# A four-layer attention and FFN kernel on one core: the two passes of norms ahead of the last attention are shared by ScalarE, GpSimd and VectorE, and a scale and shift move into the copy of the turned inputs

## The chip, the cores and the metric

The kernel runs on one core of a Trainium2 chip. The metric is the device time of one execution in microseconds, the median of the runs shown. TensorE is written PE (its weight loads PEld), VectorE DVE, ScalarE ACT, GpSimd POOL, SyncE SP.

## What is computed

The input x has 64 batches of 128 tokens with 128 features. Four layers follow one another, each an attention over a context and then an FFN, both on a layer norm of x and added back to x. The part that matters here is the last layer's FFN. It is itself a small transformer block over the normalised stream:

```python
x = x + _L3_ffn_ref(_layernorm(x, axis=-1), ...)      # hidden_states = _layernorm(x)
...
ln1 = _ln(hidden_states, ln1_weight, ln1_bias)        # a second norm, with scale and shift
qkv = (ln1 @ qkv_weight.T)...                         # 16 heads, 8 key/value heads, causal
hidden_after_attn = hidden_states + attn_out @ proj_weight.T
# then a norm, a router, and the top 2 of 8 experts
```

So ahead of this last (fifth) attention every one of the 64 batches is normalised twice in a row: once without weights (`hidden_states`, kept because it is added again later), and once more with `ln1_weight` and `ln1_bias` per feature. The sequences of this attention run across the batches: one pair of sequences is two token positions by 64 batches, so the tokens have to be regrouped.

## The kernel before, in words

All five engines run programs written out by hand, held together by counting semaphores. The stages are attention 0, a Hadamard FFN, attention 1, a convolution FFN, attention 2, an expert FFN, attention 3, `hidden_in` (the two passes of norms), attention 4, and `moe`. DVE ends each stage by counting up `stage_go`, on which the other engines wait.

**Data.** x, `h_all` and `xT_all` (a view of `xw`) are SBUF tensors of 128 tokens by 64 batches by 128 features. `rstd` and `nmr` hold, for each token and batch, the reciprocal deviation and minus the mean times it, so that a norm of one batch is one instruction with two operands per partition: `rstd * x + nmr`.

**hidden_in, first pass.** After attention 3 DVE finishes the statistics of x (`finish_stats(8)`), and counts up to `GO["ln1"]`. ACT then writes `h_all` from x, 64 ACTIVATE (L1086, eight in a turn of a loop). DVE runs one bn_stats per batch on it (L1213), each behind `h_ready`.

**hidden_in, second pass.** `finish_stats(9)` is a chain of small DVE instructions with one square root on ACT, and ends with nmr at L1199 (`GO["ln1b"]`). ACT then writes `xT_all` from `h_all`, 64 ACTIVATE again (also L1086). After every four, DVE multiplies by `rows[:, 0]`, the weight along the features (L1586), and adds `rows[:, 1]`, the bias (L1588), 128x512 each. SP loads these two rows at `GO["ln1"]`.

**Regrouping.** SP stores `xT_all` to `u_dram` in four quarters of 16 batches, 1 MB each (L430), each when DVE has finished it (`u_made`). When all four have landed (`u_out` at 64), SP loads the input of the attention item by item from `u_dram` into `xn` (L332).

**Attention 4.** It has 64 items of 128 rows, two token positions by 64 batches each. PE turns `xn` (L489), so that the features lie along the partitions; ACT copies the turned tile from PSUM into `xcT` (`copy_turned`, L914); PE projects it to queries, keys and values (L506, L501, L498). The loop is software pipelined: in one turn the engines work on items i-2 to i+2. In the order of ACT's turn: scale_q (L919), copy_max (L925), copy_out (L930), exps half 0 (L940), copy_turned, exps half 1, copy_values (L935). In the order of DVE's turn: divide (L1338, L1340), keys (L1287), maxima of groups 0 and 1 (L1306), add_out (for this attention a copy into `y_sb`, L1359, behind `xcT_ready` of item i+2, because both use one PSUM bank), values_in (L1297, behind `pv_ready`), maxima of groups 2 and 3, max_parts (L1324, L1326). PE waits for `x_done` and `vpad_ready` before it projects item i+2.

POOL has nothing to do in `hidden_in` and attention 4. Its next work is `deal` in `moe`.

Of the kernel before, what the change touches and what calls it, by code (L numbers as in the profile page):

```python
# [37 lines left out]
P = 128  # L38
NB = 64
# [24 lines left out]
_ORDER = [0, 10, 1, 11, 2, 12, 3, "ln1", "ln1b", 4, 13, "end"]  # L64
GO = {s: k + 1 for k, s in enumerate(_ORDER)}

W_IN = {0: 32, 1: 64, 2: 96, 3: 128, "ln1": 144, 4: 176, "ln2": 192}
G0 = 2 * NE * FC


def build(nc, d, out):

    with ExitStack() as ctx:
        def sb(name, shape, dt=F32):
            return ctx.enter_context(nc.sbuf_tensor(name, shape, dt))
# [20 lines left out]
        onesb = sb("onesb", [P, P], BF16)  # L96
        selb = sb("selb", [P, HG, P], BF16)
        wm = sb("wm", [P, 4, P])
        cols = sb("cols", [P, 10])
        qbias = sb("qbias", [P, 5])  # L100
        rows = sb("rows", [P, 2, P])
        stats = sb("stats", [P, NB, 6])
# [95 lines left out]
            biasf_ready bias_ready bleft_ready bias2_ready bias3_ready a_ready max_ready mparts_ready mT_out mT_ready b_ready e_ready pv_ready pvs_ready tr_ready oT_out oT_ready rec_ready eps_ready  # L198
            o_ready wo_ready xbo_ready x_done
            f_nrm f_o f_scale q0_step scaled qx_step qh_step f_xn f_T f_xT f_mm f_q f_qT f_qTs f_out f_act f_up f_gelu f_down f_acc f_cp f_back f_backT  # L200
            f_lg f_copied h_ready un_ready hn_ready hn_scaled u_made y_added x_added x_in0 x_in1 dist_in0 dist_in1 dist_in2 dist_in3 blank_ready cleared dealt slot_in0 slot_in1 slot_in2 slot_in3 z_out0 z_out1 z_out2 z_out3 z_in0 z_in1 z_in2 z_in3 m_T m_xg m_pick m_y routed x_final h_scaled tiny_ready pool_step route_dve route_pe route_act ffn2_done sp_step""".split()
        S = {n: ctx.enter_context(nc.semaphore(n)) for n in names}


# [14 lines left out]
        def nth(name, s, i, k=1, n=1):  # L219

            return (USES[name].index(s) * NB + i) * n + k
# [5 lines left out]
        def bc(ap, n):  # L227

            return ap.unsqueeze(1).to_broadcast([ap.shape[0], n, ap.shape[1]])
# [14 lines left out]
        def num(I):  # L244
            return 2 * I[0] + I[1]
# [7 lines left out]
        def at4(tensor, t):  # L253

            if isinstance(t, int):
                return tensor[:, 4 * t:4 * t + 4, :]
            return tensor[:, bass.ds(4 * t, 4), :]
# [24 lines left out]


        N_CONSTS, N_WEIGHTS = 6, 9

        @block.sync
        def _(sp):
# [135 lines left out]
                             d["L3_W2"][e].rearrange("(c p) n -> p c n", p=P)).then_inc(S["moe_w_in"], 16)  # L423

            sp.wait_ge(S["stage_go"], GO["ln1"])
            sp.dma_start(rows[:], d["rows"][5].unsqueeze(0).to_broadcast([P, 2, P])).then_inc(S["stage_w_in"], 16)
            for c in range(4):
                sp.wait_ge(S["u_made"], NB // 16 * (c + 1))
                part = slice(c * NB // 4, (c + 1) * NB // 4)
                sp.dma_start(u_dram[part].rearrange("s b n -> b s n"), xT_all[:, part, :]).then_inc(S["u_out"], 16)  # L430
            attention(4)
# [470 lines left out]
        def _(act):  # L902
# [5 lines left out]
            def attention(s):  # L908
                nk = nkeys(s)

                def copy_turned(I):
                    t, j = I
                    act.wait_ge(S["T_ready"], nth("T_ready", s, num(I)))
                    act.copy(xcT[:, j, :], front[:, 0:P]).then_inc(S["xcT_ready"], 1)  # L914

                def scale_q(I):
                    t, j = I
                    act.wait_ge(S["proj_ready"], nth("proj_ready", s, num(I)))
                    act.activation(qs[:, j, :], front[:, 0:P], ACT.Identity, bias=qbias[:, s:s + 1],  # L919
                                   scale=QSCALE[s]).then_inc(S["q_ready"], 1)  # L920

                def copy_max(I):
                    t, j = I
                    act.wait_ge(S["mT_out"], nth("mT_out", s, num(I)))
                    act.copy(mT[:, j, :], mT_ps).then_inc(S["mT_ready"], 1)  # L925

                def copy_out(I):
                    t, j = I
                    act.wait_ge(S["oT_out"], nth("oT_out", s, num(I)))
                    act.copy(oT[:, j, :], oT_ps).then_inc(S["oT_ready"], 1)  # L930

                def copy_values(I):
                    t, j = I
                    act.wait_ge(S["pv_ready"], nth("pv_ready", s, num(I)))
                    act.copy(pv_sb[:, j, :], pv_ps).then_inc(S["pvs_ready"], 1)  # L935

                def exps(I, c):
                    t, j = I
                    act.wait_ge(S["b_ready"], nth("b_ready", s, num(I)))
                    act.activation(ex[0:nk, j, c * 1024:(c + 1) * 1024], b_ps[c][0:nk, :], ACT.Exp  # L940
                                   ).then_inc(S["e_ready"], 1)

                def norm_in(I, wait=True):

                    t, j = I
                    if s == 4:
                        return
                    if wait:
                        act.wait_ge(S["T_ready"], nth("T_ready", s, num(I) - 2))
                    act.activation(xn[:, j, :], at(x, num(I)), ACT.Identity, bias=col(nmr, num(I)),  # L950
                                   scale=col(rstd, num(I))).then_inc(S["xn_ready"], 1)

                def body(I, has):
                    if has(1):
                        scale_q(item(I, 1))
                    if has(0):
                        copy_max(I)
                    if has(-2) and s != 3:
                        copy_out(item(I, -2))
                    if has(0):  # L960
                        exps(I, 0)
                    if has(2):
                        copy_turned(item(I, 2))
                    if has(0):
                        exps(I, 1)
                    if has(-1):
                        copy_values(item(I, -1))
                    if has(3):
                        norm_in(item(I, 3))

                act.wait_ge(S["stage_go"], GO[s])
                norm_in((0, 0), False)
                norm_in((0, 1), False)
                copy_turned((0, 0))
                norm_in((1, 0))
                scale_q((0, 0))
                copy_turned((0, 1))
                steps(act, body)

# [99 lines left out]

            def hidden_in():  # L1080

                def norm(dst, src, done):
                    with act.Fori(0, NB // 8) as t:
                        for j in range(8):
                            i = 8 * t + j
                            act.activation(at(dst, i), at(src, i), ACT.Identity, bias=col(nmr, i),  # L1086
                                           scale=col(rstd, i)).then_inc(S[done], 1)

                act.wait_ge(S["stage_go"], GO["ln1"])
                norm(h_all, x, "h_ready")  # L1090
                sqrt_stats(9)
                act.wait_ge(S["stage_go"], GO["ln1b"])
                norm(xT_all, h_all, "un_ready")

            def moe():
                copy = turned(13, lambda t, j: work[:, j, 0:P])
# [60 lines left out]
        def _(dve):  # L1157
# [414 lines left out]
            def hidden_in():  # L1572

                with dve.Fori(0, NB // 8) as t:
                    for j in range(8):
                        dve.wait_ge(S["h_ready"], 8 * t + j + 1)
                        bn(8 * t + j, h_all).then_inc(S["dve_step"], 1)
                chain[0] += NB
                dve.wait_ge(S["dve_step"], chain[0])
                finish_stats(9)  # L1580
                dve.wait_ge(S["stage_w_in"], W_IN["ln1"])
                L = Loop(NB // 4, 1)
                with dve.Fori(0, NB // 4) as t:
                    L.turn(t)
                    dve.wait_ge(S["un_ready"], 4 * t + 4)
                    L.mark(dve.tensor_tensor(at4(xT_all, t), at4(xT_all, t), bc(rows[:, 0, :], 4), ALU.mult))  # L1586
                    L.hold()
                    dve.tensor_tensor(at4(xT_all, t), at4(xT_all, t), bc(rows[:, 1, :], 4), ALU.add  # L1588
                                      ).then_inc(S["u_made"], 1)
                    L.end()  # L1590
                dve.wait_ge(S["u_made"], NB // 4)
                link_go(dve.memset(sm[:, 9:10], 0.0))

            def moe():
# [155 lines left out]
        def _(pool):  # L1750
            def settled():

                pool.sem_inc(S["pool_step"], 1)
# [60 lines left out]
            def expert_back():  # L1814
                for half in range(2):
                    pool.wait_ge(S["f_acc"], NE * (half + 1))
                    with pool.Fori(half * NB // 8, (half + 1) * NB // 8) as t:
                        for j in range(4):
                            pool.wait_ge(S["f_back"], 4 * t + j + 1)
                            settled()  # L1820
                            pool.tensor_copy(work[:, j, 0:P], at(h_all, 4 * t + j)).then_inc(S["f_cp"], 1)

            def blanks():

                pool.wait_ge(S["stage_go"], GO[10])
                pool.memset(zeros, 0.0).then_inc(S["blank_ready"], 1)
                settled()
                pool.memset(xw[:, 0:4, 0:ROW - 1], 0.0)
                pool.memset(xw[:, 0:4, ROW - 1:ROW], FAR).then_inc(S["blank_ready"], 1)
# [28 lines left out]
            pool.wait_ge(S["stage_go"], GO[12] + 1)  # L1858
            pool.sem_inc(S["ffn2_done"], 1)
            attention(3)  # L1860
            attention(4)
            deal()
            hand_back()
# [77 lines left out]
```

## Time and profile before

| what | value |
|---|---|
| median of 3 runs | 3376.16 us (3375.64 to 3383.22) |
| profiled execution, its own time | 3387.81 us |
| its span in the profile | 3385.8 us |
| busy in the span | PE 81%, DVE 64%, ACT 46%, POOL 22% |
| chain that ended last | PE 54%, DVE 17%, issue 11%, SP queue 6%, DMA 5%, POOL 4%, ACT 2% |

The span is what the profiler recorded from the first to the last instruction; the execution's own time has 2.0 us around it. All places in time below are microseconds from the start of this span. Busy shares are means over ten stages with different limits, so they say little about the 64 us between attention 3 and attention 4.

### The profile page before, as it was taken

What the parts mean: (1) busy time and instruction counts of PE and PEld (TensorE: products, weight loads), DVE (VectorE), ACT (ScalarE), POOL (GpSimd) and SP (SyncE); (2) the same over time, 40 slices, a digit from 0 to 9 for tenths busy, and PEclk for the clock granted to TensorE, in tenths of its full rate; (3) what the DMA queues carried; (4) which work ended last, traced back from release to release, by engine and by line L of the source; (5) the groups of instructions that cost most, each with busy time, mean ns of one, the idle gap of its engine ahead of it and who ended that gap; (6) DMA issues with size and microseconds to landing.
All of it is one profiled execution on the core that took longest, in us unless ns stands there. A gap on an engine that the chain in (4) does not pass through costs nothing.

```text
span 3385.8 us, 123504 instructions
## 1 busy us (share of the span) xinstructions
PE 2735.7 (81%) x46829; PEld 1890.6 (56%) x46829; DVE 2155.1 (64%) x6318; ACT 1558.6 (46%) x3530; POOL 738.3 (22%) x999
## 2 busy tenths in 40 slices
PE   2888887599998998899989699995599994319994
PEld 1666665477775444677754366663366663207773
DVE  5666666877776777677772477777677775612223
ACT  3444445355554333555554155556555553303331
POOL 1222230033331000000000233331000001764553
PEclk9999997599998999899989799997699995559997
DMA  7222234022223000000000011112200002112214
GB/s 207 70 68 70 68 72 153 16 48 51 51 51 122 1 0 0 16 10 10 10 7 0 9 22 20 20 20 60 66 21 21 22 22 66 52 42 72 65 44 161
DMA packets 247825, 161.41 MB, mean 48 GB/s; under 512 B 135893, under 2 KB 221819, under 8 KB 246663
## 3 DMA queue, kind: packets, MB, share of 16 engines
q1 hardware_dynamic: 238470, 145.67, 16.8%
q0 software_dynamic: 9216, 13.88, 1.2%
q8 instruction: 89, 1.46, 0.2%
q14 instruction: 50, 0.40, 0.0%
HBM read 107.89 MB, written 56.82 MB: 49 GB/s over the span
## 4 chain that ended last, share of the span: by engine, by line
PE 54%; DVE 17%; issue 11%; SPq 6%; DMA 5%; POOL 4%; ACT 2%; ACTq 0%; DVEq 0%; POOLq 0%
PE ps L585 8%; PE ps L524 6%; DVE negmax L1306 6%; PE ps L730 5%; PE ps L533 5%; PE ps L862 4%; PE ps L852 4%; DMA ffb<-b_dram 4%; POOL slots L1838 3%; PE ps L605 3%; PE ps L571 3%; PE ps L506 3%; DVE qk L1340 2%; SPq L361 2%; PE ps L600 2%
## 5 line engine op out<-in xcount | busy, mean ns | idle before, releaser
L1306 DVE TENSOR_REDUCE negmax<-ps 128x4 f32<-128x480 f32 (+1 forms) x1280 | 790.3, 659 | 324.4 <-PE ps L533 308.0
L940 ACT ACTIVATE ex<-ps 120x1024 f32<-120x1024 f32 (+1 forms) x640 | 659.9, 1033 | 240.0 <-PE ps L571 239.9
L1789 POOL TENSOR_SCALAR ffb<-ffb 128x480 bf16<-128x480 int32 (+1 forms) x128 | 232.5, 1816 | 619.9 <-PE ps L571 478.0
L561 PE MATMUL ps<-qk 32*120 32x128 f32 (+1 forms) x10240 | 362.2, 280 | 0.0
L585 PE MATMUL ps<-ex,vpad 120*32 120x128 f32 (+1 forms) x10240 | 355.1, 280 | 2.3 <-issue 1.4
L925 ACT COPY mT<-ps 128x128 bf16<-128x128 bf16 x320 | 85.2, 266 | 583.2 <-PE ps L539 583.2
L561 PEld LDWEIGHTS ps<-qk 32*120 32x120 f32 (+1 forms) x10240 | 316.7, 186 | 0.0
L585 PEld LDWEIGHTS ps<-ex,vpad 120*32 120x32 f32 (+1 forms) x10240 | 265.9, 111 | 57.3 <-issue 53.8
L1838 POOL DMA_INDIRECT slots<-xw,slot_of x128 | 132.1, 1032 | 582.4 <-DVEq L1684 540.9
L533 PE MATMUL ps<-qk 32*128 32x480 bf16 (+1 forms) x1280 | 252.8, 389 | 2.3 <-DVE qk L1287 1.7
L1287 DVE SCALAR_TENSOR_TENSOR qk<-ps,cols,cpack 128x480 f32<-128x480 f32 (+1 forms) x320 | 228.7, 715 | 40.0 <-ACT qk L919 40.0
L1797 POOL TENSOR_TENSOR x<-x,rows 128x128 f32 (+1 forms) x192 | 87.2, 455 | 672.7 <-ACT xn L950 357.8
L1126 ACT ACTIVATE ex<-ps 128x512 f32<-128x512 f32 x160 | 95.5, 597 | 279.1 <-PE ps L852 279.1
L524 PE MATMUL ps<-ffb,identb 32*32 32x480 bf16 x3072 | 155.3, 380 | 82.2 <-DMA ffb<-b_dram 67.5
L1848 POOL DMA_INDIRECT z<-h_all,z_row x160 | 155.7, 973 | 156.6 <-DVE pick_c L1700 109.3
L571 PE MATMUL ps<-mT,selb 32*120 32x128 bf16 (+1 forms) x5120 | 183.9, 223 | 1.8 <-ACT mT L925 1.8
L730 PE MATMUL ps<-h_all,xqT 128*128 128x512 f32 x384 | 184.4, 617 | 0.0
L489 PE MATMUL ps<-cpack,xn 128*128 128x128 f32 x320 | 89.9, 281 | 110.9 <-DMA xn<-u_dram 68.4
L919 ACT ACTIVATE qk<-ps,qbias 128x128 f32<-128x128 f32 x320 | 117.6, 368 | 114.7 <-PE ps L501 113.2
L1715 DVE TENSOR_TENSOR h_all<-ps,pick_c 128x512 f32<-128x512 f32 x40 | 27.7, 692 | 218.7 <-PE ps L862 218.7
L498 PE MATMUL ps<-xcT,wm 128*128 128x128 f32 x640 | 160.7, 334 | 2.5 <-ACT xcT L914 1.8
L862 PEld LDWEIGHTS ps<-w_sb,ex 128*128 128x128 f32 x1280 | 149.1, 192 | 18.7 <-issue 18.7
(242 smaller groups left out, 5065.1 us busy)
## 6 DMA issues: line engine op xcount, KB each, us to landing
ffb<-b_dram SPq DMA_DIRECT2D x256, 90.0 KB, 2.4
ctxT<-in_ctxT SPq DMA_DIRECT2D x256, 60.0 KB, 1.8
ffb<-in_mask SPq DMA_DIRECT2D x256, 60.0 KB, 2.0
slots<-xw SPq DMA_DIRECT2D x1, 10560.0 KB, 31.0
h_all<-slots SPq DMA_DIRECT2D x40, 264.0 KB, 2.8
z<-xw SPq DMA_DIRECT2D x1, 8192.0 KB, 24.5
b_dram<-bparts SPq DMA_DIRECT2D x64, 90.0 KB, 1.9
w_sb<-in_L_W SPq DMA_DIRECT2D x2, 2048.0 KB, 10.2
```

What stands on the lines that cost most here:

```text
L524: pe.matmul(a_ps[c][32 * m:32 * m + 32, 0:HG * nk], identb[of, of], bc(bias4(j)[of, m, :], HG), start=True, stop=False, skip_group_check=True)
L533: pe.matmul(a_ps[c][:, 0:HG * nk], high(qs[of, j, :]), high(kblk[of, j, 0:HG * nk]), start=False, stop=True, skip_group_check=True).then_i ...
L561: pe.matmul(bank(g)[:, k * P:(k + 1) * P], kblk[of, j, k * nk:(k + 1) * nk], qs[of, j, :], start=False, stop=False, skip_group_check=True)
L571: mm = pe.matmul(bank(g)[:, k * P:(k + 1) * P], selb[of, k, 0:nk], mT[of, j, :], start=False, stop=True, skip_group_check=True)
L585: mm = pe.matmul(pv_ps[of, b * P:(b + 1) * P], vpad[0:nk, j, 2 * k + b, of], ex[0:nk, j, h * P:(h + 1) * P], start=b == 0 and k == 0, stop ...
L730: mm = pe.matmul(ps[:, j, :], xqT[:, j, tap:tap + P], wconv[:, tap, :], start=False, stop=tap == 2)
L862: mm = pe.matmul(ps[:, 4 + g % 2, r * P:(r + 1) * P], hid[:, g % 2, c, r * P:(r + 1) * P], w2_sb[:, e, c, :], start=c == 0, stop=c == FC - 1)
L940: act.activation(ex[0:nk, j, c * 1024:(c + 1) * 1024], b_ps[c][0:nk, :], ACT.Exp).then_inc(S["e_ready"], 1)
L1287: dve.scalar_tensor_tensor(kblk[:, j, 0:HG * nk].rearrange("p (a n) -> p a n", a=HG), bc(front[:, P:P + nk], HG), cols[:, 2 * s + 1:2 * s ...
L1306: dve.tensor_reduce(negmax[:, j, HG * g:HG * g + HG], a_ps[g % 2][:, 0:HG * nk].rearrange("p (a n) -> p a n", a=HG), AX.X, ALU.max, negate ...
L1789: pool.tensor_scalar(mask4[:, j, :, :].rearrange("p c n -> p (c n)"), raw[:, j, :, :].rearrange("p c n -> p (c n)"), 0.0, MASKED, ALU.is_e ...
L1838: pool.indirect_dma_start(slots, bass.IndirectOffsetOnAxis(slot_of[:, c, i:i + 1], 0), xw[:, i, :], None, bounds_check=NE * CAP - 1, oob_i ...
```

## The change

The first pass goes to two engines: in each turn of eight batches POOL writes batches 0 and 1 of `h_all` with a `tensor_scalar` (multiply, add, two operands per partition), ACT the other six. DVE takes its statistics in the order 2 to 7, then 0 and 1. The second pass goes to two engines as well: ACT writes batches 0 to 2 of each turn, DVE the other five with a `tensor_scalar`. DVE's two passes over the tile for scale and shift are gone, and so is the load of the two rows. Scale and shift now stand in two more columns of `cols`, and are applied in `copy_turned` of attention 4, where the features lie along the partitions. SP's stores wait for both engines' counters.

```diff
-W_IN = {0: 32, 1: 64, 2: 96, 3: 128, "ln1": 144, 4: 176, "ln2": 192}
+W_IN = {0: 32, 1: 64, 2: 96, 3: 128, 4: 160, "ln2": 176}
...
-        cols = sb("cols", [P, 10])
+        cols = sb("cols", [P, 12])
...
+        NORM_POOL, NORM_ACT = 2, 3
...
             sp.wait_ge(S["stage_go"], GO["ln1"])
-            sp.dma_start(rows[:], d["rows"][5].unsqueeze(0).to_broadcast([P, 2, P])).then_inc(S["stage_w_in"], 16)
             for c in range(4):
-                sp.wait_ge(S["u_made"], NB // 16 * (c + 1))
+                sp.wait_ge(S["un_ready"], 2 * NORM_ACT * (c + 1))
+                sp.sem_inc(S["sp_step"], 1)
+                sp.wait_ge(S["u_made"], 2 * (8 - NORM_ACT) * (c + 1))
...
                     act.wait_ge(S["T_ready"], nth("T_ready", s, num(I)))
+                    if s == 4:
+                        act.activation(xcT[:, j, :], front[:, 0:P], ACT.Identity, bias=cols[:, 11:12],
+                                       scale=cols[:, 10:11]).then_inc(S["xcT_ready"], 1)
+                        return
                     act.copy(xcT[:, j, :], front[:, 0:P]).then_inc(S["xcT_ready"], 1)
...
-                def norm(dst, src, done):
+                def norm(dst, src, done, some):
                     with act.Fori(0, NB // 8) as t:
-                        for j in range(8):
+                        for j in some:
...
-                norm(h_all, x, "h_ready")
+                norm(h_all, x, "h_ready", range(NORM_POOL, 8))
...
-                norm(xT_all, h_all, "un_ready")
+                norm(xT_all, h_all, "un_ready", range(NORM_ACT))
...
                 with dve.Fori(0, NB // 8) as t:
-                    for j in range(8):
-                        dve.wait_ge(S["h_ready"], 8 * t + j + 1)
+                    for j in list(range(NORM_POOL, 8)) + list(range(NORM_POOL)):
+                        if j < NORM_POOL:
+                            dve.wait_ge(S["hp_ready"], NORM_POOL * t + j + 1)
+                        else:
+                            dve.wait_ge(S["h_ready"], (8 - NORM_POOL) * t + j - NORM_POOL + 1)
                         bn(8 * t + j, h_all).then_inc(S["dve_step"], 1)
...
-                dve.wait_ge(S["stage_w_in"], W_IN["ln1"])
-                L = Loop(NB // 4, 1)
-                with dve.Fori(0, NB // 4) as t:
-                    L.turn(t)
-                    dve.wait_ge(S["un_ready"], 4 * t + 4)
-                    L.mark(dve.tensor_tensor(at4(xT_all, t), at4(xT_all, t), bc(rows[:, 0, :], 4), ALU.mult))
-                    L.hold()
-                    dve.tensor_tensor(at4(xT_all, t), at4(xT_all, t), bc(rows[:, 1, :], 4), ALU.add
-                                      ).then_inc(S["u_made"], 1)
-                    L.end()
-                dve.wait_ge(S["u_made"], NB // 4)
+                with dve.Fori(0, NB // 8) as t:
+                    for j in range(NORM_ACT, 8):
+                        normalise(at(xT_all, 8 * t + j), 8 * t + j, h_all).then_inc(S["u_made"], 1)
+                dve.wait_ge(S["u_made"], (8 - NORM_ACT) * NB // 8)
...
+            def hidden_in():
+
+                pool.wait_ge(S["stage_go"], GO["ln1"])
+                settled()
+                for t in range(NB // 8):
+                    for j in range(NORM_POOL):
+                        i = 8 * t + j
+                        pool.tensor_scalar(at(h_all, i), at(x, i), col(rstd, i), col(nmr, i), ALU.mult, ALU.add
+                                           ).then_inc(S["hp_ready"], 1)
...
             attention(3)
+            hidden_in()
             attention(4)
```

## Rows read from the trace of the kernel before

**Rows 1.** Busy time by stretch, attention 3's end to attention 4.

```profile
core 0: us, PE busy (x) PEld busy (x) DVE busy (x) ACT busy (x) POOL busy (x), PEclk, DMA share, GB/s
2336.00:2366.00 30.00, 0.00 (x0) 0.00 (x0) 21.81 (x77) 25.18 (x66) 0.00 (x0) 0.50 0.02 5
2366.00:2396.00 30.00, 0.00 (x0) 0.00 (x0) 24.34 (x41) 24.99 (x65) 0.00 (x0) 0.50 0.35 105
...
2440.00:2780.00 340.00, 328.08 (x7153) 232.90 (x7141) 257.40 (x611) 174.67 (x386) 0.00 (x0) 1.00 0.09 22
```

**Rows 2.** Chain that ended last, between the passes and attention 4: start, us.

```profile
2395.38 5.80 DMA u_dram<-xw
...
2401.81 2.12 DMA xn<-u_dram
...
2404.06 0.46 PE ps L489
```

**Rows 3.** Timeline of ACT and DVE in both passes: start, us, engine.

```profile
2340.68 15.49 ACT L1086 ACTIVATE h_all<-x,nmr,rstd  x40 [1.61 <-DVE nmr L1199]
...
2359.54 5.86 ACT L1086 ACTIVATE h_all<-x,nmr,rstd  x15
...
2363.03 2.84 DVE L1213 BATCH_NORM_STATS2 stats<-h_all  x8 [0.24 <-issue]
...
2368.51 0.23 DVE L1199 SCALAR_TENSOR_TENSOR nmr<-t,rstd 128x64 f32<-128x64 f32 x1
2369.06 24.73 ACT L1086 ACTIVATE xw<-h_all,nmr,rstd  x64 [1.24 <-DVE nmr L1199]
...
2394.66 0.69 DVE L1588 TENSOR_TENSOR xw<-xw,rows 128x512 f32 x1
```

**Rows 4.** Timeline, narrow windows: two neighbouring bn_stats in one turn's start.

```profile
2347.66 0.29 DVE L1213 BATCH_NORM_STATS2 stats<-h_all  x1 [0.25 <-issue]
...
2347.90 0.29 DVE L1213 BATCH_NORM_STATS2 stats<-h_all  x1
```

**Rows 5.** Instructions of one Pool line each: duration ns min/median/max.

```profile
L1797 POOL TENSOR_TENSOR x<-x,rows x192: 450/455/462, 65.5 to 1737.8; 128x128 f32 x168, 128x128 f32<-128x128 f32 x24
...
L1821 POOL COPY qk<-h_all x64: 291/296/297, 1844.9 to 1926.1; 128x128 f32 x64
...
L1789 POOL TENSOR_SCALAR ffb<-ffb x128: 1815/1816/1840, 667.4 to 2317.3; 128x480 bf16<-128x480 int32 x64, 128x480 bf16<-128x480 uint8 x64
```

**Rows 6.** Timeline of DVE, expert FFN: norms in a loop's turn, then written out.

```profile
1765.43 1.36 DVE L1209 TENSOR_SCALAR xn<-x,rstd,nmr 128x128 f32 x4 [0.41 <-DVE nmr L1199]
...
1766.99 1.33 DVE L1209 TENSOR_SCALAR xn<-x,rstd,nmr 128x128 f32 x4 [0.20 <-PE ps L777]
...
1777.55 1.12 DVE L1209 TENSOR_SCALAR xn<-x,rstd,nmr 128x128 f32<-128x128 f32 x4 [0.23 <-PE ps L777]
```

**Rows 7.** DMA rate while the first store runs, 2376 to 2384, slices of 0.2 us.

```profile
GB/s 0 0 0 0 0 0 0 0 0 115 317 292 294 305 294 297 287 307 289 300 289 294 307 294 294 287 292 87 0 0 0 0 0 0 0 0 0 0 0 0
```

**Rows 8.** ACT's copies and activations, attention 4 (first two), first pass (third).

```profile
L914 ACT COPY xcT<-ps 128x128 f32<-128x128 f32 x55 | 14.3, 259 | 0.0
...
L919 ACT ACTIVATE qk<-ps,qbias 128x128 f32<-128x128 f32 x56 | 20.6, 368 | 40.4 <-PE ps L501 40.4
...
L1086 ACT ACTIVATE h_all<-x,nmr,rstd x64 | 24.7, 480 | 1.6 <-DVE nmr L1199 1.6
```

**Rows 9.** Timeline of one turn of attention 4, in part.

```profile
2603.86 0.26 ACT L914 COPY xcT<-ps 128x128 f32<-128x128 f32 x1
...
2604.23 0.29 DVE L1359 COPY y_sb<-ps 128x128 f32<-128x128 f32 x1 [0.27 <-ACT xcT L914]
...
2604.71 0.29 DVE L1297 TENSOR_TENSOR vpad<-ps,rows 128x128 f32<-128x128 f32 x1 [0.18 <-PE ps L585]
...
2605.34 1.29 DVE L1306 TENSOR_REDUCE negmax<-ps 128x4 f32<-128x512 f32 x2 [0.34 <-PE ps L533]
...
2607.61 0.14 PEld L600 LDWEIGHTS ps<-cpack,qk 128*128 128x128 f32 x1 [0.32 <-DVE qk L1340]
```

More of the change, by code:

```diff
@@ L200, in build @@
             f_nrm f_o f_scale q0_step scaled qx_step qh_step f_xn f_T f_xT f_mm f_q f_qT f_qTs f_out f_act f_up f_gelu f_down f_acc f_cp f_back f_backT
-            f_lg f_copied h_ready un_ready hn_ready hn_scaled u_made y_added x_added x_in0 x_in1 dist_in0 dist_in1 dist_in2 dist_in3 blank_ready cleared dealt slot_in0 slot_in1 slot_in2 slot_in3 z_out0 z_out1 z_out2 z_out3 z_in0 z_in1 z_in2 z_in3 m_T m_xg m_pick m_y routed x_final h_scaled tiny_ready pool_step route_dve route_pe route_act ffn2_done sp_step""".split()
+            f_lg f_copied h_ready hp_ready un_ready hn_ready hn_scaled u_made y_added x_added x_in0 x_in1 dist_in0 dist_in1 dist_in2 dist_in3 blank_ready cleared dealt slot_in0 slot_in1 slot_in2 slot_in3 z_out0 z_out1 z_out2 z_out3 z_in0 z_in1 z_in2 z_in3 m_T m_xg m_pick m_y routed x_final h_scaled tiny_ready pool_step route_dve route_pe route_act ffn2_done sp_step""".split()
         S = {n: ctx.enter_context(nc.semaphore(n)) for n in names}
@@ L1915 @@
                      a["L3_xattn_bq"], a["L3_xattn_bk"], zr, zr], axis=1)[by_slot]
+    cols = np.concatenate([cols, a["L3_ffn_ln1_weight"][:, None], a["L3_ffn_ln1_bias"][:, None]], axis=1)
     rows = np.stack([np.stack(v) for v in (
```

## The prediction

> **What bounds the kernel now.** I read the views in this order: the page's slices, for the stage; then busy time by stretch; then the chain that ended last in that stretch; then the timelines of the two engines in it. In the first the reader is to see a hole: from 2336 to 2396 PE has no instruction at all, its granted clock is 0.50, and POOL has none either, while ACT and DVE are each busy for some 22 to 25 of every 30 us [rows 1]. So this stretch is bound by ACT and DVE, and everything behind it waits: the chain goes from the last DVE instruction through the last store (5.80 us) and the first load of the attention (2.12 us) to PE's first transpose at 2404.06 [rows 2]. A microsecond less in the passes is a microsecond less in the whole, as long as stores and loads behind them keep their length. In attention 4, on the other hand, PE is busy for 328.08 of 340 us at a granted clock of 1.00 [rows 1]; there ACT has room, and an ACT instruction costs something only where somebody waits for it.
>
> Within the passes, ACT issues 40 norms in 15.49 us, each 0.48 long: (15.49 - 0.48)/39 = 0.385 us apart [rows 3, 8]. The first pass ends with ACT at 2365.40 and with DVE's last bn_stats at 2365.87; nmr of the second norm is there at 2368.74, and the second pass ends at 2394.66 + 0.69 = 2395.35 [rows 3]. DVE follows ACT in both passes: in a turn the first two bn_stats, for which the data were there, start 0.24 us apart [rows 4], far below ACT's 0.385.
>
> **First pass.** ACT keeps 48 of 64 norms: 47 x 0.385 + 0.48 = 18.6 us from 2340.68, so its last one ends at 2359.25. DVE finishes 0.47 us behind ACT's last now (2365.40 to 2365.87), and has POOL's two batches of the last turn behind that: 2359.25 + 0.47 + 2 x 0.24 = 2360.2. Can DVE keep up? Its turn is eight bn_stats, 7 x 0.24 + 0.29, and 0.25 between turns [rows 4]: 2.22 us against ACT's 6 x 0.385 = 2.31. It can, barely. Saved: 2365.87 - 2360.2 = 5.7 us. If the new waits make DVE's distance 0.30, the turn is 2.64 and DVE ends about 2341.4 (0.7 after ACT's first start, an estimate) + 8 x 2.64 - 0.25 = 2362.3, saving 3.6; this is the lower bound that I keep, since rows 4 show the same kind of wait.
>
> POOL's 16 instructions run beside this. No row shows a POOL tensor_scalar on 128x128 float32 with two operands per partition. Nearest: the copy at 0.296 (one input) and the tensor_tensor at 0.455 (two inputs), both 128x128; the tensor_scalar takes 1.816 for 128x480 with a conversion from integer, 0.48 if all of it scaled with the columns [rows 5]. I take 0.5 us, nearest the last; the ends are 0.30 and 1.82. POOL is hidden as long as two fit in ACT's turn of 2.31, so up to 1.15 us each. Above that the pass ends at 2340.7 + 16 d + 0.5, d being its price; at 1.82 that is 2370.3, 4.4 us later than before. Behind POOL's instructions on its own queue stands only attention 4's empty body and then `deal`, hundreds of microseconds later. DVE's wait for POOL holds its next turn of statistics; ACT runs on regardless.
>
> One rule speaks against this split. Rows 5 show POOL's 192 tensor_tensor all within 450 to 462 ns, from 65.5 to 1737.8, on an execution in which DVE is busy for 64% of the span: no stretching. The Trainium skill, GPSIMD Engine Reference, section Key points, says that POOL shares its SBUF interfaces with VectorE and contends with DVE instructions in a two-port mode or with two SBUF inputs. bn_stats has one input, and I find no row of it that contends; DVE's tensor_scalar comes only in the second pass, when POOL is done. If they took turns all the same, DVE's turn would be 2.22 + 2 x 0.5 = 3.22 us, and the first pass would end near 2366.9 instead of 2365.87. That is a rival below.
>
> **Between the passes** finish_stats is unchanged: 2365.87 to 2368.74 is 2.87 us [rows 3].
>
> **Second pass.** ACT has 24 norms, 24 x 0.385 = 9.2 us, and is no longer the bound. DVE has 40. Its norm in the expert FFN is the same instruction: in a loop four take 1.33, in the written-out form 1.12, each about 0.345 long [rows 6]; so the distance is (1.33 - 0.345)/3 = 0.33 with three operands addressed by a register, and 0.26 with none. That is 0.023 for each such operand; the new one has four, which makes 0.35 (estimate from these rows). A turn of five is 4 x 0.35 + 0.345 + 0.25 for the turn itself [rows 4] = 2.0; eight are 16.0 less the last gap, 15.7. It starts 0.41 us after nmr, as in rows 6: 16.1 us from nmr to the last norm. Before, it was 2395.35 - 2368.74 = 26.6. Saved: 10.5 us. The bounds are 0.33 and 0.42 (each addressed operand costing twice that and more): turns of 1.9 and 2.3, 15.4 and 18.2 us, saved 11.2 and 8.4. The 32 tensor_tensor that go (0.69 each, 22 us of DVE) are paid for in this sum: they were beside ACT, except for the last pair.
>
> **Stores.** A quarter is two turns, so every 4.0 us a store of 1.05 MB is issued; it moves at some 295 GB/s for 3.6 us [rows 7]. They do not pile up; were DVE faster than 1.8 us a turn, they would. The last one keeps its 5.80 us, because the loads of `wm` and `rows` for attention 4 are issued behind it as before. SP's added wait for `un_ready` is over long before that for `u_made`. The load of the rows that goes was issued at the start of the first pass and nobody waited for it: 0.
>
> **Attention 4.** copy_turned takes 0.26 now. With a bias per partition an ACTIVATE from PSUM takes 0.37, and one from SBUF with bias and scale per partition 0.48 [rows 8]: the new one lies between, I take 0.48, so +0.22 (bounds +0.11 and +0.26). Who waits for it: DVE's copy into `y_sb` starts 0.11 us after the copy ends, and ends at 2604.52; values_in starts at 2604.71 behind PE, and ends at 2605.00; the maxima start at 2605.34 behind PE [rows 9]. So `y_sb` may slip 0.19 and values_in 0.34 more before the maxima do, about 0.5 together. PE projects behind `vpad_ready` and then has 0.32 of waiting at L600 in this turn. ACT's own second exps slips by 0.22, and copy_values behind it; by_row follows later still. I cost it at nothing in 62 turns because of this cover; without it, it would be 64 x 0.22 = 14 us. For the first two items it lies on the way: +0.4.
>
> **Sum.** 5.7 + 10.5 - 0.4 = 15.8 us saved. Of the profiled execution, 3387.81, that leaves 3372.0. Its time lies 11.7 above the median; the saving is a difference within it, so I take it from the median: 3376.16 - 15.8 = 3360.4 us. What a measurement of this kernel can tell from no change is 0.3%, 10.1 us.
>
> **The rivals.**
> 1. POOL's instruction is dear. At 1.82 us the first pass loses 4.4 instead of gaining 5.7: 10.1 - 4.4 = 5.7 saved, 3370.5. For it: the only tensor_scalar of POOL in the trace; against it: that one has 3.75 times the columns. Chance 0.05.
> 2. Slower than before. Same place, but the price beyond all rows: the first pass has to lose more than the 10.1 that the rest saves, so 2341.2 + 16 d - 2365.87 > 10.1, d above 2.2 us; above 2.8 us it is slower by more than 0.3%, and at 3.0 the time is 3389. For it only that two operands per partition are nowhere to be seen on POOL. Chance 0.03; with what may disturb attention 4 beyond rival 4, 0.05.
> 3. POOL and DVE take turns at SBUF: the first pass ends 1.0 later than before, 10.1 - 1.0 = 9.1 saved, 3367.1. Chance 0.05.
> 4. The longer copy is not hidden, and each turn of attention 4 grows by 0.22: 16.2 - 14.1 = 2.1 saved, 3374.1, no change that can be told. For it: DVE waits for this very copy in nearly every turn [rows 9]. Against: the 0.5 us behind it. It would be slower only if a turn grew by more than 0.25. Chance 0.08.
>
> My forecast has 0.77. Its own range is 3356 to 3365: 17 us or more if DVE's distance is 0.33, 12 if both it and the statistics are at their slow ends. The range to 8 in 10 or more reaches to rivals 3 and 1: 3355 to 3371, which leaves out rivals 2 and 4. Faster by over 0.3% is most of the forecast, less the slow corner of it where both bounds meet or the runs scatter (they span 7.6 us before): 0.77. Within 0.3%: rivals 1, 3, 4: 0.18. Slower: 0.05.
>
> **What would show it.** POOL: 16 instructions of about 0.5 us in the first pass, and no wait of L1213 for them. First pass: 48 ACTIVATE of `h_all` 0.385 apart, DVE's last bn_stats 19.8 us after nmr (25.5 now). Second pass: DVE's 40 tensor_scalar about 0.35 apart, ACT done in 9 to 10 us, from nmr to the last norm 16.1. Then store 5.8 and load 2.1 as before. Attention 4: copy_turned at 0.48, the maxima still right behind PE's L533. Wrong it would be if DVE's distance in the second pass were above 0.5 (register work for four addressed operands), or if L1359 pushed the maxima.

## The result, and the profile after

The changed kernel takes 3368.87 us (median of 7 runs, 3361.4 to 3369.77), the kernel before 3376.66 (7 runs, 3375.64 to 3385.82). The ratio is 0.9963, with a 95% interval of 0.995 to 0.9977: 0.4% faster. The forecast was 3360.4 in a range of 3355 to 3371, and faster. In the stretch that the change touches, 14.3 us are saved; the medians show 7.8. Both numbers are explained below.

Timeline of the changed kernel through both passes (start, us, engine, line, what, idle before it and what ended it), in part:

```profile
2336.39 0.23 DVE L1205 SCALAR_TENSOR_TENSOR nmr<-t,rstd 128x64 f32<-128x64 f32 x1
2336.92 6.88 POOL L1832 TENSOR_SCALAR h_all<-x,rstd,nmr 128x128 f32<-128x128 f32 x16 [20.80 <-DVE nmr L1205]
2336.95 18.57 ACT L1092 ACTIVATE h_all<-x,nmr,rstd  x48 [1.63 <-DVE nmr L1205]
...
2354.76 2.46 DVE L1219 BATCH_NORM_STATS2 stats<-h_all  x8 [0.32 <-ACT h_all L1092]
2357.54 2.46 DVE L1219 BATCH_NORM_STATS2 stats<-h_all  x8 [0.32 <-issue]
...
2362.64 0.22 DVE L1205 SCALAR_TENSOR_TENSOR nmr<-t,rstd 128x64 f32<-128x64 f32 x1
2363.19 9.35 ACT L1092 ACTIVATE xw<-h_all,nmr,rstd  x24 [1.24 <-DVE nmr L1205]
2363.29 1.46 DVE L1215 TENSOR_SCALAR xw<-h_all,rstd,nmr  x5 [0.43 <-DVE nmr L1205]
...
2375.01 1.45 DVE L1215 TENSOR_SCALAR xw<-h_all,rstd,nmr  x5 [0.22 <-issue]
```

POOL is done after 6.9 us of the first pass, one norm every 0.43 us, and ACT is done at 2355.52. But DVE's last bn_stats ends at 2360.00, 4.5 us behind ACT. Before, it ended 0.47 behind ACT [rows 3]. A turn of eight bn_stats takes it 2.78 us, from 2354.76 to 2357.54. In the second pass the five norms of a turn take 1.45 us and the last one alone 0.35, so they are (1.45 - 0.35)/4 = 0.275 apart.

The chain that ended last, behind the second pass, against [rows 2]:

```profile
2376.48 6.70 DMA u_dram<-xw
...
2383.81 2.07 DMA xn<-u_dram
...
2386.02 0.46 PE ps L491
```

The whole stretch, from the first nmr's end to PE's first transpose, is 2386.02 - 2336.62 = 49.4 us, against 2404.06 - 2340.36 = 63.7. I use this length for the experiments, because it comes out alike to a tenth of a microsecond where the code is the same, while whole executions scatter. Its parts (rounded; the last row lies behind the stretch):

| part, us | before | after | forecast |
|---|---|---|---|
| first nmr to last bn_stats | 25.5 | 23.4 | 19.8 |
| last bn_stats to second nmr | 2.9 | 2.9 | 2.9 |
| second nmr to last norm | 26.6 | 13.6 | 16.1 |
| last norm to PE, with store and load | 8.7 | 9.6 | 8.7 |
| sum | 63.7 | 49.4 | 47.5 |
| PE's start to attention 4's last `y_sb` | 410.5 | 410.4 | 410.9 |

### The profile page after: what moved, and what is told of

The parts are those of the page before. It is cut to its first block, busy times and chain, and to the rows that moved or that the text cites. A ratio compares the mean times of both kernels' runs of the same rounds, so it can differ in the third digit from the quotient of the medians.

```text
span 3367.5 us, 123435 instructions
## 1 busy us (share of the span) xinstructions
PE 2733.8 (81%) x46829; PEld 1887.4 (56%) x46829; DVE 2146.6 (64%) x6326; ACT 1547.2 (46%) x3474; POOL 743.8 (22%) x1015
## 4 chain that ended last, share of the span: by engine, by line
PE 54%; DVE 17%; issue 11%; SPq 6%; DMA 5%; POOL 4%; ACT 2%; DVEq 1%; ACTq 0%; POOLq 0%
PE ps L587 8%; PE ps L526 6%; DVE negmax L1312 6%; PE ps L732 5%; PE ps L535 5%; PE ps L864 4%; PE ps L854 4%; DMA ffb<-b_dram 4%; POOL slots L1850 4%; PE ps L607 3%; PE ps L573 3%; PE ps L508 3%; DVE qk L1346 2%; SPq L362 2%; PE ps L602 2%
```

## The experiments

Each is the changed kernel but for the edit shown. "The stretch" is the sum above. Where five rounds are not named, the kernel was executed and profiled once, so I compare stretches and not whole times. How closely a length repeats: six profiles (the changed kernel twice and four of the experiments) have the same code on POOL, ACT and DVE up to the last bn_stats, and in all six it ends 23.4 us after nmr. The kernel before was profiled once.

**DVE's statistics written out.**

```diff
-                with dve.Fori(0, NB // 8) as t:
+                for t in range(NB // 8):
                     for j in list(range(NORM_POOL, 8)) + list(range(NORM_POOL)):
```

> The changed kernel with DVE's 64 bn_stats of the first pass written out, so that no address or wait needs a register. Measured from nmr of the first norm to DVE's last bn_stats (23.4 us in the changed kernel, 25.5 before). Theory A (the register work of DVE's own queue sets the 0.32 us between two bn_stats): distance 0.20 to 0.24 where the data are there, DVE follows ACT, the stretch is 19.8 us, and PE starts 3.6 us sooner after nmr, 45.8 instead of 49.4, if the stores follow. Rival B (bn_stats itself is slowed by ACT and POOL beside it): distance stays near 0.3, stretch stays near 23.4.

```profile
2343.36 18.60 ACT L1092 ACTIVATE h_all<-x,nmr,rstd  x48 [1.63 <-DVE nmr L1205]
2343.95 18.71 DVE L1219 BATCH_NORM_STATS2 stats<-h_all 128x6 f32<-128x128 f32 x64 [0.93 <-ACT h_all L1092]
```

This timeline of its first pass has all 64 bn_stats in one row without a stall: 18.71 us, ending 0.7 us behind ACT. From nmr to the last one it is 19.6 us, and the stretch is 45.6 (49.4). Theory A holds. Where the data are there, two bn_stats now start 0.19 us apart. The engine was fast enough; its instruction queue, which works out addresses and counts in registers between the instructions, was not. The queue's own rows (DVEq) say what it did. Register instructions of one line each, duration in ns min/median/max, first and last start; first the kernel before, at its wait for `h_ready` and at bn_stats:

```profile
L1576 DVEq ALU_OP  x56: 40/40/40, 2341.4 to 2365.2; - x56
...
L1213 DVEq ALU_OP  x56: 40/40/52, 14.9 to 32.5; - x56
```

then the changed kernel, at its wait for `h_ready` and at bn_stats:

```profile
L1585 DVEq ALU_OP  x40: 40/40/40, 2337.8 to 2358.8; - x40
...
L1219 DVEq ALU_OP  x104: 40/40/52, 16.1 to 2359.6; - x104
```

Before, the wait counts 8t + j + 1 and takes one ALU_OP in seven of the eight batches of a turn, and bn_stats had 56 of its own in the whole kernel, none of them after 32.5 us. Now the wait for ACT counts 6t + j - 1, and bn_stats has 48 more, six in a turn. My reading is that the two can't share 8t any longer; the next experiment bears it out. A free distance of 0.24 us [rows 4] has become (2.46 - 0.29)/7 = 0.31 in the mean, and the gap between turns 0.32. Within the changed kernel's turn the trace tells the two kinds apart: bn_stats with an ALU_OP of its own, behind a wait with another, start 0.32 apart. The one that has none of its own, for the first of POOL's batches, starts 0.26 behind its neighbour. So most of the 0.07 us lies at the bn_stats' own ALU_OP.

**No share for POOL.**

```diff
-        NORM_POOL, NORM_ACT = 2, 3
+        NORM_POOL, NORM_ACT = 0, 3
```

> The changed kernel with ACT writing all eight batches of a turn in the first pass, none on POOL; second pass as changed. Theory A: without POOL the pass is bound by ACT again, 64 x 0.385, and DVE's waits get cheaper to address, so from nmr to the last bn_stats 25.5 us: 2.1 us more than the changed kernel, PE's start 51.5 us after nmr. Rival B (POOL's share brings nothing because DVE is the bound at 2.79 us a turn whoever writes): 23.4 or thereabouts, PE's start 49.4.

```profile
2346.02 24.72 ACT L1092 ACTIVATE h_all<-x,nmr,rstd  x64 [1.61 <-DVE nmr L1205]
...
2368.37 2.84 DVE L1219 BATCH_NORM_STATS2 stats<-h_all  x8 [0.24 <-issue]
```

and the register instructions at its bn_stats:

```profile
L1219 DVEq ALU_OP  x56: 40/40/52, 15.0 to 32.6; - x56
```

25.5 us to the last bn_stats, as before the change, and a stretch of 51.5. Theory A holds. The wait counts 8t + j + 1 again, and with that the 48 register instructions are gone and the free distance is 0.25, as before (0.24 in rows 4). POOL's share is worth 2.1 us as it stands, and 5.9 with the statistics written out (51.5 against 45.6).

**Scale and shift moved, nothing shared.** ACT writes all of both passes.

```diff
-        NORM_POOL, NORM_ACT = 2, 3
+        NORM_POOL, NORM_ACT = 0, 8
...
-                with dve.Fori(0, NB // 8) as t:
-                    for j in range(NORM_ACT, 8):
-                        normalise(at(xT_all, 8 * t + j), 8 * t + j, h_all).then_inc(S["u_made"], 1)
-                dve.wait_ge(S["u_made"], (8 - NORM_ACT) * NB // 8)
+                dve.wait_ge(S["un_ready"], NB)
```

> Only scale and shift are moved: ACT alone writes both passes (64 and 64), DVE has no work in the second pass. Theory A (sharing brings the gain, the move of scale and shift makes it possible): the second pass is ACT's 64 x 0.385 = 24.7 us from its start, so from nmr to PE's start about 33.5 in the second pass instead of 35.3 before, and from the first nmr 25.5 + 2.9 + 33.5 = 61.9 against 63.7 before: 1.8 us saved of 14.3. Rival B (DVE's two passes over the tile cost more than their tail, by port or by queue): more than 4 us saved.

SP's wait for `u_made` is gone with it. The stretch is 62.1 us: 1.6 saved, where 1.8 was expected. Theory A holds. DVE's 32 tensor_tensor were beside ACT but for the last pair. Their removal pays, beyond these 1.6 us, only because DVE is then free for 40 of the 64 norms. (Its one execution took 3402.37 us, 3.3 more than the one of the kernel before beside it. Single whole times can't show 1.6 us.)

**Four of eight on ACT in the second pass.**

```diff
-        NORM_POOL, NORM_ACT = 2, 3
+        NORM_POOL, NORM_ACT = 2, 4
```

> The changed kernel with four instead of three of eight batches on ACT in the second pass, so DVE has 32 instead of 40. Compute alone would end 1.2 us sooner (turn 1.54 us on ACT, 1.39 on DVE, against 1.67). Theory A (the four stores of 1 MB, back to back at 297 GB/s, have become the bound of the second pass): the first store is issued 0.3 us sooner, PE's start comes 0.3 us sooner or less, and the last store takes 7.5 us or more from issue to landing instead of 6.7. Rival B (the norms are still the bound): PE's start 1.2 us sooner, last store near 6.7.

The norms end 12.75 us after the second nmr instead of 13.6, and PE starts no sooner: the stretch is 49.4. What the norms gave, the last store took, as the chain of this kernel has it:

```profile
2384.24 7.46 DMA u_dram<-xw
```

The changed kernel's DMA rate from 2366 to 2384, in 40 slices, shows why. It stands at 295 or so from the first store to about 2381, with a short dip between one store and the next. The last store has landed at 2383.2:

```profile
GB/s 0 0 0 212 299 295 295 297 297 295 201 307 297 296 295 299 295 266 237 307 292 298 296 298 294 283 214 310 298 292 296 300 287 279 162 176 323 350 285 30
```

Stores are issued 3.3 us apart and each moves for 3.6 [rows 7]. Theory A holds, with a gain of 0.0 and a last store of 7.46 us (0.3 or less, and 7.5 or more, expected): the transfers of the second pass are the bound now, and no longer its norms.

**Attention 4's weights loaded early.**

```diff
             sp.wait_ge(S["stage_go"], GO["ln1"])
+            stage_weights(4)
             for c in range(4):
```

`stage_weights(4)` is the two loads of `wm` and `rows`, which no longer stand in `attention(4)`.

> The changed kernel with the loads of attention 4's weights and rows (0.38 MB) issued at the start of the first pass, not behind the last store. Theory A (the transfers are the bound behind the second pass, and these loads share their time with the last stores): the last store takes 5.5 us instead of 6.7, PE's start comes 1.2 us sooner, 48.2 after the first nmr instead of 49.4. Rival B (the landing of the last store is latency, whatever runs beside it): less than 0.3 us.

```profile
2388.29 6.05 DMA u_dram<-xw
```

The last store takes 6.05 instead of 6.70 and the stretch is 49.0: 0.4 us saved, between the two theories, so neither holds. These loads cost the last store 0.65 us and not 1.2, and 0.2 of that goes again behind it: the load of `xn` takes 2.20 instead of 2.07, and what stands around it 0.06 more.

**More work for ACT in attention 4.** One ACTIVATE more, then two, ahead of the copy, into tiles that nobody reads.

```diff
                     if s == 4:
+                        act.activation(xqT[:, j, 0:P], front[:, 0:P], ACT.Identity, bias=cols[:, 11:12],
+                                       scale=cols[:, 10:11])
                         act.activation(xcT[:, j, :], front[:, 0:P], ...
```

> The changed kernel with one more ACTIVATE of the same form in front of copy_turned in attention 4, into a tile that nobody reads: 64 more on ACT, about 0.36 us each. It tests the cover under which I costed the longer copy at nothing. Theory A (behind the copy DVE has some 0.3 us and PE some 0.3 us to spare): from PE's start to the last copy into y_sb, 410.4 us in both kernels, it becomes 412 to 418. Rival B (ACT's order sets the turn): 64 x 0.36 = 23 us more, 433.

> The changed kernel with two more ACTIVATE of the same form in front of copy_turned in attention 4, into two tiles that nobody reads: about 0.72 us more on ACT per turn. With one more the attention took 413.1 us from PE's start to the last y_sb, against 410.4. Theory A: the cover of some 0.35 us is used up by the first of them, and each turn grows by 0.3 to 0.45 us: 430 to 440. Rival B (ACT's order sets the turn from the first nanosecond): 46 us more, 456. Rival C (ACT has room for all of it): under 417.

One turn of the changed kernel, in part, against [rows 9]:

```profile
2585.37 0.45 ACT L917 ACTIVATE xcT<-ps,cols 128x128 f32<-128x128 f32 x1
...
2585.94 0.29 DVE L1365 COPY y_sb<-ps 128x128 f32<-128x128 f32 x1 [0.46 <-ACT xcT L917]
...
2586.22 0.29 DVE L1303 TENSOR_TENSOR vpad<-ps,rows 128x128 f32<-128x128 f32 x1
...
2586.86 1.29 DVE L1312 TENSOR_REDUCE negmax<-ps 128x4 f32<-128x512 f32 x2 [0.34 <-PE ps L535]
```

and the kernel with two more:

```profile
2643.29 0.47 ACT L921 ACTIVATE xcT<-ps,cols 128x128 f32<-128x128 f32 x1
...
2644.35 1.28 DVE L1316 TENSOR_REDUCE negmax<-ps 128x4 f32<-128x512 f32 x2
...
2644.67 0.48 PE L500 MATMUL ps<-xcT,wm 128*128 128x128 f32 x2 [0.61 <-DVE vpad L1307]
```

With one more, the attention takes 413.1 us instead of 410.4; with two more, 432.2. Theory A holds in both. The 2.7 us of the first are no price per turn. From the eleventh `y_sb` to the sixty-first it takes 306.96 us against 306.83 in the changed kernel. Ahead of the eleventh it takes 4.0 more, where the clock also rose later (see the last section), and behind the sixty-first 1.4 less. With two more, the fifty turns take 321.74, 0.30 more for each. The ACTIVATE start 0.34 us apart, so the first is covered and the second nearly not at all. Behind the longer copy some 0.3 us of cover were left, as the prediction had it. In the changed kernel the maxima still wait 0.34 for PE; with two more that wait is gone, and PE stands for 0.61 us.

**The changed kernel again,** five rounds.

> The changed kernel once more, five rounds beside the kernel before, to settle how large the saving is in the whole time. Theory A (the saving is what the stretch itself shows, 14.3 us; the medians of seven differ by 7.8 only because executions of either kernel scatter by 5 to 10 us in stages that the change does not touch): difference of the medians 10 to 19 us, ratio about 0.9958. Rival B (some 6 us are given back elsewhere, in attention 4 or behind it): difference of 5 to 9 us, ratio about 0.9977.

3380.61 us (8 runs) against 3394.52 (13 runs): 13.9 less, ratio 0.9956 (0.994 to 0.9971). Its stretch is 49.4 in this profile too. Theory A holds.

**A version built on these readings.**

```diff
-        NORM_POOL, NORM_ACT = 2, 3
+        NORM_POOL, NORM_ACT = 4, 3
...
-                with dve.Fori(0, NB // 8) as t:
+                for t in range(NB // 8):
...
             sp.wait_ge(S["stage_go"], GO["ln1"])
-            for c in range(4):
-                sp.wait_ge(S["un_ready"], 2 * NORM_ACT * (c + 1))
+            stage_weights(4)
+            for c in range(8):
+                sp.wait_ge(S["un_ready"], NORM_ACT * (c + 1))
```

Both passes of DVE are written out. Each part of the store is 8 batches now, and the landing of all is awaited at 128.

> A version built on what the traces show: the changed kernel with DVE's instructions of both passes written out, POOL's share of the first pass raised from 2 to 4 of 8, the loads of attention 4's weights at the start of the first pass, and the store in eight parts of 0.5 MB. Theory A: first pass bound by POOL at 32 x 0.42 and ACT at 32 x 0.385 = 13.4 us, last bn_stats 14.6 us after nmr instead of 23.4 (8.8 saved); second pass bound by the stores, first one issued 1.7 us sooner, 1.3 us less traffic behind: 3.0 saved. PE's start 37.6 us after the first nmr instead of 49.4, and 26 us less than the kernel before: ratio 0.992. Rival B (POOL's tensor_scalar and DVE's bn_stats get in each other's way once POOL works through the whole pass, or DVE's unheld distance is above 0.25 us): first pass 17 us or more, PE's start above 40.

```profile
2358.04 13.74 POOL L1837 TENSOR_SCALAR h_all<-x,rstd,nmr 128x128 f32<-128x128 f32 x32 [21.82 <-DVE nmr L1210]
2358.07 12.43 ACT L1097 ACTIVATE h_all<-x,nmr,rstd  x32 [1.63 <-DVE nmr L1210]
2358.66 13.45 DVE L1224 BATCH_NORM_STATS2 stats<-h_all 128x6 f32<-128x128 f32 x64 [0.93 <-ACT h_all L1097]
...
2375.00 10.35 DVE L1220 TENSOR_SCALAR xw<-h_all,rstd,nmr 128x128 f32<-128x128 f32 x40
```

The stretch is 37.9 us (37.6 expected), 25.8 less than before the change: 14.4 to the last bn_stats, then 10.4 for the second pass. Five rounds gave 3372.23 us (6 runs) against 3399.90 (11 runs) beside it, ratio 0.9908 (0.9882 to 0.9934). The three engines end the first pass within 1.6 us of each other; behind the second, the stores take the rest (last norm to PE 10.3 us). It is faster than the kernel before. With the changed kernel it was not executed side by side; its stretch is 11.5 us shorter, and the interval of its ratio lies below that of the changed kernel (0.994 to 0.9971). What each of its four edits gives in this company was not tried apart.

## Why the prediction was right, and where its sum was off

The direction and the place were right, and the time fell into the range. Part of that is luck. The sum was 15.8 (16.2 in the stretch, less 0.4 in attention 4), and the stretch gave 14.3: three of its terms were mis-sized, and because one of them erred the other way (3.6 and 0.9 too much, 2.5 too little), the stretch is off its 16.2 by only 1.9. And 3368.87 us lies outside the forecast's own range of 3356 to 3365. It is within 3355 to 3371 because that range was widened for rivals 1 and 3, and neither of them came true; what took the median there was the scatter of executions, told below.

- **First pass, forecast 5.7, measured 2.1.** The step that failed is "Can DVE keep up? ... It can, barely". It took the free distance of 0.24 us from the loop before and held that the new waits were of the same kind. They need another register instruction, and the turn became 2.78 us, not 2.22. Even my lower bound of 3.6 was too high: it allowed 0.30 between bn_stats, where it became 0.31, and 0.25 between turns, where it became 0.32. That is 1.1 us over eight turns; the first turn, 0.3 longer than the others, is most of the rest.
- **POOL, forecast 0.5 us each, measured 0.44, one every 0.43.** Rival 1 and rival 2, a dear POOL, fell.
- **Rival 3, POOL and DVE in turns, fell.** In the changed kernel a turn of DVE took 2.46 us of bn_stats beside POOL (from 2340.83) and the same behind it (from 2354.76). In the last version all three worked for some 12 us at once, DVE with bn_stats 0.19 us apart, and POOL's norms were 0.43 apart as in the changed kernel. The Trainium skill, GPSIMD Engine Reference, section Key points, tells of contention with DVE instructions in a two-port mode or with two SBUF inputs. bn_stats has one input, and these rows agree with the rule.
- **Second pass, forecast 10.5, measured 13.0.** DVE's distance was 0.275 and not 0.35. I took four instructions' 1.33 us from a loop in which each also waits, and added for a fourth register operand. The new loop has no waits. That this is the reason is argued and was not tried; the last version has the same 40 norms written out, 0.256 apart, so the loop's registers cost only 0.02 here. I take both errors for one: I priced the work of DVE's queue by the tile operation and not by what the turn asks of the queue.
- **Stores, forecast no change, measured 0.9 worse.** The forecast said that they pile up below 1.8 us a turn; DVE's turn was 1.67, and they did: the last one took 6.70 and not 5.80. The condition was right, and the faster DVE met it.
- **Attention 4, forecast +0.4, measured -0.1,** within what profiles of it differ by (407.5 to 411.2 us in the nine without the extra copies). The copy took 0.453 and not 0.48, and was covered. Rival 4 fell: cover of 0.3 us was left.
- **Slips in the sums of the bounds.** With DVE's distance at 0.42 the second pass comes to 18.4 us by its own terms, not 18.2. With 0.33 the whole saves 16.5, not "17 us or more". So the forecast's own range reaches down to 3359.7, and no term stands behind 3356.

Why the medians show 7.8 and the stretch 14.3: the seven executions of either kernel span 8 to 10 us, and the profiles show such scatter in stages that no edit touches: the first nmr ends anywhere from 2336.6 to 2357.7 us in the eleven profiles. The two profiled ones differ by 18.5 (3387.81 and 3369.27): 14.3 in the stretch, 3.7 ahead of it, 0.2 in attention 4 and 0.3 elsewhere. The first seven runs of the kernel before lie in two groups, four at 3375.6 to 3376.7 and three at 3383.2 to 3385.8, so its median is near its fastest. Five more rounds, with 8 and 13 runs, gave 13.9. What splits the runs of before into groups was not looked into.

## What to carry to other kernels

Where an engine issues short instructions in a loop, count what its queue does for each. Here a wait and an address that count in different multiples of the loop's register (6t and 8t) cost 0.07 us more per bn_stats of 0.29 than a pair that both count in 8t, and writing 64 of them out gave 3.8 us. When a pass is shared out, work out who is next: here DVE's queue in the first pass, then the stores in the second, and a better split of the norms then gave nothing. For a small gain compare the length of the touched stretch in two profiles, not two medians.

## What was not expected of the hardware

The granted clock of PE does not come up at one fixed time after attention 4 starts. Busy time by stretch, from about 4 us after PE's first transpose (columns as in rows 1), the kernel before and then the changed one:

```profile
2408.00:2416.00 8.00, 6.20 (x74) 3.80 (x74) 3.75 (x8) 0.84 (x3) 0.00 (x0) 0.50 0.04 10
2416.00:2424.00 8.00, 7.90 (x108) 5.00 (x102) 3.89 (x8) 4.08 (x7) 0.00 (x0) 0.50 0.04 10
```

```profile
2390.00:2398.00 8.00, 5.88 (x66) 3.73 (x66) 3.90 (x9) 0.82 (x2) 0.00 (x0) 0.50 0.03 8
2398.00:2406.00 8.00, 7.01 (x120) 4.54 (x120) 4.02 (x9) 4.47 (x7) 0.00 (x0) 0.75 0.04 10
```

After some 50 to 70 us without a matmul the clock is at its lower level, 0.50, in both. In the second stretch it is 0.50 before and 0.75 after; it was 0.94 with the statistics written out, 0.91 with the weights loaded early and 0.50 with four norms on ACT. Attention 4 took 407.6, 407.5 and 411.1 us in the last three. Of the nine profiles without extra copies these are the lowest two and the second highest. But the time does not follow the clock of this stretch all the way: at 0.75 in the changed kernel it was 410.4, at 0.50 in the kernel before 410.5. Up to the eleventh `y_sb` the nine differ by 2.5 us, from there to the sixty-first eight of them by 0.2, so what differs lies in the first items. That up to about 3 us of an execution hang on when the clock rises is therefore likely and not shown, and neither is that the two groups of runs come from such rises. With one more ACTIVATE the clock rose later than in any of the nine (0.50 in the second stretch, 0.68 in the third, where the nine have 0.96 or more).
